# Scaling the feed-forward weights once, and squaring and copying the layer's sums on ScalarE instead of VectorE

**Profiler page.** How to read it: one execution, slowest core, us unless ns; L and a number is a source line. 1 busy time by engine, 2 the same in 40 slices (tenths; PEclk the granted TensorE clock), 3 DMA queues, 4 the chain that set the end, 5 groups by cost and what they waited for, 6 DMA issues and landing times.

```text
span 705.0 us, 14532 instructions
## 1 busy us (share of the span) xinstructions
PE 584.5 (83%) x4988; PEld 381.8 (54%) x4988; DVE 531.7 (75%) x1218; ACT 398.9 (57%) x794; POOL 432.4 (61%) x461
## 2 busy tenths in 40 slices
PE   0176677999899999988999999899998889876774
PEld 0044456555456665645666656556666657653342
DVE  6774896768997587899968767898597766774644
ACT  3657466354456534446666575555674756657481
POOL 3657698446676434769565575675565657758341
PEclk9999689999999999999999999999999989995555
DMA  7454221342212314231312132314112222221000
GB/s 213 132 167 143 76 65 52 95 123 66 76 31 74 102 39 116 85 105 42 103 58 72 50 105 75 99 39 114 53 47 59 74 78 82 72 63 57 28 9 15
DMA packets 61433, 55.56 MB, mean 79 GB/s; under 512 B 8544, under 2 KB 49536, under 8 KB 61360
## 3 DMA queue, kind: packets, MB, share of 16 engines
q1 hardware_dynamic: 61360, 54.64, 26.5%
HBM read 48.12 MB, written 6.49 MB: 77 GB/s over the span
## 4 chain that ended last, share of the span: by engine, by line
PE 39%; DVE 24%; issue 13%; POOL 9%; ACT 8%; DMA 4%; SPq 2%; POOLq 0%; ACTq 0%; DVEq 0%
PE gate_ps L1124 11%; PE up_ps L1124 8%; POOL pr_lo L637 4%; DVE mx L909 4%; PE y_ps L1145 3%; PE y_ps L1147 3%; PE y_ps L1146 3%; DVE gate_ps L861 3%; PE av_ps L1220 2%; PE score_ps L1199 2%; DVE th L868 2%; PE score_ps L1184 2%; ACT pr L748 2%; PE misc_ps L1239 2%; ACT xn L784 2%
## 5 line engine op out<-in xcount | busy, mean ns | idle before, releaser
L602 POOL TENSOR_TENSOR h_lo<-hb,h_hi 128x512 f16<-128x512 f32 (+1 forms) x125 | 125.7, 1006 | 98.2 <-ACT h_hi L710 98.2
L637 POOL TENSOR_TENSOR pr_lo<-pr,pr_hi 128x512 f16<-128x512 f32 x120 | 139.1, 1164 | 34.5 <-ACT pr_hi L753 34.5
L702 ACT ACTIVATE th<-gate_ps 128x512 f32<-128x512 f32 (+1 forms) x125 | 63.4, 507 | 153.1 <-PE gate_ps L1124 124.8
L1145 PE MATMUL y_ps<-w_hi,h_hi 128*128 128x256 f16 x400 | 110.8, 277 | 3.6 <-POOL h_lo L602 3.6
L1147 PE MATMUL y_ps<-w_hi,h_lo 128*128 128x256 f16 x400 | 110.8, 277 | 0.0
L1146 PE MATMUL y_ps<-w_lo,h_hi 128*128 128x256 f16 x400 | 110.8, 277 | 0.0
L1124 PE MATMUL gate_ps<-xT_hi,w_hi 128*128 128x512 f16 (+1 forms) x250 | 86.6, 346 | 24.5 <-DVE th L868 21.7
L909 DVE TENSOR_REDUCE mx<-score_ps 128x2 f32<-128x512 f32 x112 | 76.6, 686 | 28.1 <-PE score_ps L1184 27.5
L861 DVE SCALAR_TENSOR_TENSOR gate_ps<-th,gate_ps 128x512 f32<-128x512 f32 (+1 forms) x110 | 63.8, 580 | 42.4 <-ACT th L702 42.0
L1124 PE MATMUL up_ps<-xT_hi,w_hi 128*128 128x512 f16 (+1 forms) x250 | 86.8, 347 | 5.0 <-DVE hb L880 4.6
L748 ACT ACTIVATE pr<-score_ps 128x512 f32<-128x512 f32 x128 | 75.2, 587 | 24.1 <-PE score_ps L1199 21.2
(11 more groups left out here) (174 smaller groups left out, 1308.8 us busy)
## 6 DMA issues: line engine op xcount, KB each, us to landing
cb<-c_scratch SPq DMA_DIRECT2D x24, 256.0 KB, 3.5
qz<-experts SPq DMA_DIRECT2D x13, 384.0 KB, 3.5
arena<-experts SPq DMA_DIRECT2D x12, 384.0 KB, 4.0
cb<-c_scratch SPq DMA_DIRECT2D x28, 128.0 KB, 3.2
ks<-k_scratch SPq DMA_DIRECT2D x96, 32.0 KB, 1.8
qz<-q_scratch SPq DMA_DIRECT2D x96, 32.0 KB, 1.9
cb<-c_scratch SPq DMA_DIRECT2D x12, 224.0 KB, 3.1
cb<-c_scratch SPq DMA_DIRECT2D x12, 192.0 KB, 2.7
```

Source lines behind the costliest of these rows:

```text
L602: nc.gpsimd.tensor_tensor(h_lo[t % (LAG + 1)][:, 0:tok], hb[t % 2][:, 0:tok], h_hi[t % (LAG + 1)][:, 0:tok], ALU.subtract).then_inc(h_lo_r ...
L637: nc.gpsimd.tensor_tensor(pr_lo[(8 * m + e) % 3][:, :], pr[e % 2][:, :], pr_hi[e % 4][:, :], ALU.subtract).then_inc(pr_lo_ready, 1)
L1145: nc.tensor.matmul(dst, rows_hi, w_hi[:, 2, j, :], start=(j == 0 and b % 2 == 0), stop=False, skip_group_check=True)
```

**Timings so far.**

| | before |
|---|---|
| median of 3 runs (lowest, highest) | 702.23 us (701.45, 704.35) |
| the profiled execution: time, span | 706.79 us, 705.0 us |
| TensorE matmul busy | 584.5 us (83%) |
| VectorE busy | 531.7 us (75%) |
| ScalarE busy | 398.9 us (57%) |
| GpSimd busy | 432.4 us (61%) |
| mean granted TensorE clock | 0.934 |

**Computes.**

```python
x = x + wkv(layernorm(x), ctx)              # recurrent mixing, w and u
x = x + moe(layernorm(x))                   # 16 experts, 6 chosen, and a shared one
x = x + attention(layernorm(x), ctx, ctx)   # 8 heads
x = x + ball_ffn(layernorm(x), weight, scale)

def ball_ffn(x, weight, scale):             # weight 256 x 256, scale 256
    out = jnp.einsum('bln,nk->blk', x, weight) * scale
    v_norm = jnp.maximum(jnp.linalg.norm(out, axis=-1, keepdims=True), 1e-7)
    out = out * (jnp.tanh(v_norm) / (v_norm + 1e-7))
    o_norm = jnp.maximum(jnp.linalg.norm(out, axis=-1, keepdims=True), 1e-7)
    return out * jnp.minimum(0.99 / o_norm, 1.0)
```

**Modification.** The scale, one number for each output feature, is multiplied into the two halves of the feed-forward weights in SBUF, once, at sequence 0. For every sequence ScalarE squares the sums straight from the bank (with a summed output) into `fo`, then overwrites `fo` with a plain copy of the bank, and only that copy releases the bank. VectorE's scaling and squaring go. The normalization into `x4n` no longer waits for the squaring of the sequence before.

```diff
--- before.py
+++ after.py
@@ -431,6 +431,7 @@
         misc_written = sem("misc_written")
         misc_read = sem("misc_read")
         square_ready = sem("square_ready")
+        ffn_scaled = sem("ffn_scaled")
         norm_ready = sem("norm_ready")
         norm1_ready = sem("norm1_ready")
         tanh1_ready = sem("tanh1_ready")
@@ -760,13 +761,18 @@
                                              ACT.Copy).then_inc(v_hi_ready, 1)
                 if a == plan["att_turn"] + 2:
                     act.wait_ge(nmean4_ready, m + 1)
-                    if m >= 1:
-                        act.wait_ge(square_ready, m)
                     nc.scalar.activation(x4n[:, :], xb, ACT.Identity, bias=nmean4[:, :], scale=rstd4[:, :]).then_inc(x4_ready, 1)
                 if a == plan["x4_turn"]:
                     act.wait_ge(misc_written, misc_no[("x4", m)])
                     nc.scalar.activation(x4T[:, :, :], misc_ps[:, 0:FEAT].rearrange("p (h t) -> p h t", h=HALF),
                                          ACT.Copy).then_inc(misc_read, 1)
+                if a == plan["ffn"]:
+                    act.wait_ge(misc_written, misc_no[("ffn", m)])
+                    if m >= 1:
+                        act.wait_ge(res_ready, m)
+                    nc.scalar.activation(fo[:, :], misc_ps[:, 0:FEAT], ACT.Square, accum_out=sc[:, 0:1]).then_inc(square_ready, 1)
+                    act.wait_ge(square_ready, m + 1)
+                    nc.scalar.activation(fo[:, :], misc_ps[:, 0:FEAT], ACT.Copy).then_inc(misc_read, 1)
                 if a == plan["ffn"] + 3:
                     act.wait_ge(norm1_ready, m + 1)
                     nc.scalar.activation(sc[:, 3:4], sc[:, 2:3], ACT.Tanh).then_inc(tanh1_ready, 1)
@@ -930,16 +936,10 @@
                     norm_stats([xb], [stats4[:, :]], [mv4[:, :]], (ve4[:, :], mv4[:, 1:2]), var4_ready)
                 if a == plan["att_turn"] + 2:
                     shift_mean(rstd4_ready, m + 1, [nmean4[:, :]], [mv4[:, 0:1]], [rstd4[:, :]], nmean4_ready)
-                if a == plan["ffn"]:
-                    dve.wait_ge(misc_written, misc_no[("ffn", m)])
-                    if m == 0:
-                        dve.wait_ge(consts_in, 16 * N_CONSTS)
-                    else:
-                        dve.wait_ge(res_ready, m)
-                    nc.vector.tensor_tensor(fo[:, :], misc_ps[:, 0:FEAT], ffn_s[:, :], ALU.mult).then_inc(misc_read, 1)
-                    dve.wait_ge(misc_read, misc_no[("ffn", m)])
-                    nc.vector.tensor_tensor_reduce(x4n[:, :], fo[:, :], fo[:, :], 1.0, 0.0, ALU.mult, ALU.add,
-                                                   sc[:, 0:1]).then_inc(square_ready, 1)
+                if m == 0 and a == plan["x4_turn"]:
+                    dve.wait_ge(consts_in, 16 * N_CONSTS)
+                    for h in range(HALF):
+                        nc.vector.tensor_tensor(ffn_sb[:, h, :], ffn_sb[:, h, :], ffn_s[:, :], ALU.mult).then_inc(ffn_scaled, 1)
                 if a == plan["ffn"] + 2:
 
                     dve.wait_ge(norm_ready, m + 1)
@@ -953,6 +953,7 @@
                     link(nc.vector.tensor_scalar(sc[:, 7:8], sc[:, 1:2], sc[:, 6:7], MAX_NORM, ALU.mult, ALU.max))
                     link(nc.vector.reciprocal(sc[:, 8:9], sc[:, 7:8]))
                     link(nc.vector.tensor_scalar(sc[:, 9:10], sc[:, 8:9], sc[:, 6:7], MAX_NORM, ALU.mult, ALU.mult))
+                    dve.wait_ge(misc_read, misc_no[("ffn", m)])
                     nc.vector.scalar_tensor_tensor(xb, fo[:, :], sc[:, 9:10], xb, ALU.mult, ALU.add).then_inc(res_ready, 1)
 
             def shift_mean(rstd_ready, no, dst, mean, scale, nmean_ready):
@@ -1235,6 +1236,8 @@
                 if a == plan["ffn"]:
                     misc_free(("ffn", m))
                     pe.wait_ge(misc_read, misc_no[("x4", m)])
+                    if m == 0:
+                        pe.wait_ge(ffn_scaled, HALF)
                     for h in range(HALF):
                         ins = nc.tensor.matmul(misc_ps[:, 0:FEAT], x4T[:, h, :], ffn_sb[:, h, :], start=(h == 0), stop=(h == HALF - 1))
                     ins.then_inc(misc_written, 1)
```

**Forecast.** No engine was taken as always busy; the last-ending chain ran 39% through TensorE, 24% VectorE, 8% ScalarE. Gains of 2.1 + 0.35 + 0.4, near 2.8 us, gave 699.6 us, range 695.5 to 704.5 us.

**Outcome.** Change in run time: -0.28%.

| | before | after |
|---|---|---|
| median of 20 runs (lowest, highest) | 702.42 us (700.68, 706.36) | 700.88 us (699.89, 702.88) |
| ratio after / before, 95% interval | | 0.9972 (0.9961 to 0.9984) |
| the profiled execution: time, span | 706.79, 705.0 us | 702.29, 700.2 us |

The ratio is a gain of 2.0 us, between 1.1 and 2.7 us. The two profiled executions lie 4.8 us apart in span, more than the kernels do: the one of before was slower than its median, with a granted clock of 0.93 between 550 and 600 us where the changed kernel had 1.00. So whole spans can't be compared here, but stretches at an equal clock can.

The account below looks back on a forecast made before the run.

Parts of the forecast that it names:

- likeliest class: Whole kernel: time within 0.5% of before, chance 0.48, against 0.37 for faster and 0.15 for slower by over 0.5%.
- The failed step: All 16 sequences: 13.6 us off VectorE at 24% gains 3.3 us, 14.4 us onto ScalarE at 8% costs 1.2: 2.1 net.
- The rival: Each sequence's sums: ScalarE waits before exponentials, holds bank for two operations, TensorE stalls 0.5 us; 8 us, near 707; slower 0.15.
- one ScalarE squaring replace two VectorE operations ahead of the root: Last sequence, sums to root: 0.97 us with two VectorE operations becomes about 0.6 with one squaring, some 0.35 us gained.
- the normalization of the last sequence start without its wait: Last sequence: normalization starts 1.4 us sooner, but bank is held to about 695.5 us against transpose at 695.93; 0.4 us gained.

**Why the prediction was right in its number and wrong in where the gain lay.**

The forecast was 699.6 us, a gain of 2.8 us, with 695.5 to 704.5 us as its range; measured were 700.88 us and a gain of 2.0 us. The direction, the range and the likeliest class (within 0.5%) held. Of its terms one failed outright, and a gain that the forecast did not know of made up for most of it. That the number came out near is luck.

**Main cause of the outcome.** The kernel got 2.0 us faster because its last 44 us became 3.4 us shorter (44.30 to 40.90 us from the feed-forward product of sequence 12 to the last residual sum), while the part ahead, under the expert layers, became about 2 us longer. From the product of sequence 0 to that of 10 it takes 362.6 us in the changed kernel, against 360.2 us at the same clock in a kernel that has the old way there and the new one only for the last four sequences. With the new way for the last four sequences alone the kernel took 700.28 us, ratio 0.9963 (0.9945 to 0.9981); with it for the first twelve alone 704.13 us, ratio 1.0019 (1.0005 to 1.0033).

**The failed step: moved work weighted by shares of the chain.** The forecast gave VectorE's 13.6 us a worth of 24% and ScalarE's 14.4 us a price of 8%, 2.1 us net, spread over the run. For the first twelve sequences the net is a loss of 1.3 us. From the product of sequence 0 to that of 6, at full clock, the two weights do not show at all: three of the six stretches between products change by at most 0.01 us, and the other three are longer by 0.45 to 0.49 us each, because TensorE waits 0.46 us longer for the shared bank (264.99 to 266.39 us in sum). So there the relief of VectorE bought nothing that the traces show, and the price was paid at the bank and not in ScalarE's time. ScalarE's time can cost more than its share too: further copies, 19.5 us of them in the first twelve sequences behind the bank's release, cost 7 us, over a third of their length, although ScalarE is busy for only 59% of the span; in three of the six stretches they cost at most 0.02 us and in one 2.25 us, where the clock was 0.95 against 1.00. The shares of the chain say through which engines one execution's end is reached; they are not what an added or removed instruction is worth in a given stretch.

**The rival was partly real.** The forecast's way to slower was that ScalarE waits for the sums in front of its other work and holds the shared bank for two operations, at 0.5 us for each sequence, 8 us in all. The hold of the bank is real: TensorE's waits for it under the expert layers grew from 1.6 to 3.5 us, and holding it some 1.2 us longer still, for twelve sequences, cost a further 6 us, part of which went with a lower clock. ScalarE's delay of its other work is there too (from 240 to 650 us VectorE's waits for the gates' tanh grew from 19.4 to 26.2 us), but three of the six stretches up to sequence 6 got no longer by it, and what it costs in the later ones is not separated. The 0.5 us was right for one place: the release comes 0.46 us later for TensorE. But the bank was needed at once in only 4 places there, not after every sequence, so the size was near 2 us and not 8.

**The end, mechanism right, size a little low.** For the last sequences the forecast let one ScalarE squaring replace two VectorE operations ahead of the root, and the normalization of the last sequence start without its wait. These two terms of 0.35 and 0.4 us came out as 0.42 (from the last product to the last residual sum, 5.55 to 5.13 us) and 0.66 us (from the product of sequence 14 to that of 15, 5.06 to 4.40 us). The second is nearly all the lifted wait on the squaring: with that wait alone removed the stretch was 4.46 us. The pair of ScalarE operations and the read of the summed output take 0.38, 0.19 and 0.38 us, 0.96 us together, against the 0.9 us of the forecast; they overlap a little and end 0.87 us after the start of the first.

**What was missed: 2.3 us at sequences 12 and 13.** The trace of the kernel before has VectorE idle for 2.2 and 2.5 us before its scaling, waiting for the product, and the forecast has no term for this. Behind that wait stood the statistics and a maximum of other sequences, and the subtraction for which TensorE waits before its next scores. With the sums on ScalarE, which had nothing urgent behind it there, the maximum starts 2.53 us instead of 3.72 after the product, and the next scores 2.93 instead of 4.05. With nothing moved to ScalarE but VectorE's two operations put behind that other work, 1.0 of these 2.3 us came back in the trace; the other 1.3 us need the operations gone from VectorE, or at least came only so. In the time of that kernel, ratio 1.0009 (0.9993 to 1.0025), the 1.0 us was not to be seen, and why is open. That the end as a whole gains from the new way is shown by the kernel with it for the last four sequences alone, and the clock is no rival: from the product of 12 to that of 13 it took 14.41 us at a clock of 0.62 with the old way and 13.10 us at 0.50 with the new.

**What to carry to other kernels.**

Moving an operation that waits for another engine moves the wait as well (at sequence 12 VectorE's idle 2.22 us before the sums became 3.37 us of ScalarE's), and what counts is which queue has urgent work behind it at that point; this can differ from stage to stage, so a move can be taken for some iterations alone (here the last four gain 2.6 us and the first twelve lose 1.3). When the operation reads a shared PSUM bank, count how long the bank stays held until its release, and look up who wants it next (here 0.46 us in each of 4 places). Price a move by the stretch of time in which it falls, not by the engine's share of the chain over the whole run.

**What the runs showed of the hardware that was not expected.**

ScalarE's square with a summed output of 128x256 from PSUM took 0.38 us, as long as the plain copy, and its sum came through a separate instruction of 0.19 us.

Stretches of the last 44 us that hold the same instructions mostly repeat to 0.02 us between executions of different kernels (one differed by 0.28 us), also where their granted clocks were 0.50 and 0.76. What scatters the time is ahead of them: with the same instructions up to sequence 12's product, but for one wait and the place of an unused output, it started between 653.90 and 658.54 us. Most of this, 3.75 us, arose in the one stretch from the product of sequence 8 to that of 9. The early trace has TensorE waiting 1.3 us there for a DMA of attention queries and then needing 0.39 us for two multiplications of 256 columns; in the late one it waited 2.7 us, the same two took 0.61 us behind it, and the clock over the stretch was 0.89 against 1.00.

Under the expert layers the move of work from VectorE to ScalarE did not pay, although VectorE was the busier of the two: from the product of sequence 0 to that of 10, with the old way, VectorE was busy for 291.14 of 360.40 us, 81%, and ScalarE for 213.38 us, 59%; with the new way the stretch took 2.4 us more. No run here has VectorE busy throughout, so none shows the same move there.
